# Ternary weight rounding moved to the transposed layout, with group means taken by a block matmul, and the second batch's first projection tiles issued ahead of the first output projection

### Which function is being tuned?

```python
def ternary_quant(w_fp32, g=64):
    w = w_fp32.astype(jnp.bfloat16)
    w_g = w.reshape(-1, g)
    scale = jnp.clip(jnp.mean(jnp.abs(w_g), axis=-1, keepdims=True), 1e-08, None)
    q = jnp.clip(jnp.round(w_g / scale), -1, 1)
    w_hat = (q * scale).reshape(w.shape)
    return w + jax.lax.stop_gradient(w_hat - w)

mod = (_silu(c) @ wmod).reshape(8, 6, 1, -1)          # sa, ca, ga, sb, cb, gb
h = _layernorm(x) * (1 + ca) + sa                     # x: (8, 512, 256) fp32
# attention: proj = h @ w_in.T, split in q, k, v, a, g; per 64 tokens a decayed running sum
# of tanh(k) * v; y = gate * (q_normed * memory) + (1 - gate) * v
x = x + ga * (y @ w_out.T)                            # w_in (1280, 256), w_out (256, 256)
h = _layernorm(x) * (1 + cb) + sb
gate, up = split(h @ ternary_quant(w_gate_up).T)      # w_gate_up (2048, 256)
hn = rms_norm(silu(gate) * up)
x = x + gb * (hn @ ternary_quant(w_proj).T)           # w_proj (256, 1024)
```

### What was edited?

The unit of the ternary work is now 1,024 columns (six units, `UNITS`: four of w_gate_up and two of w_proj), and it is done with the weights already transposed. For each unit TensorE transposes the fp32 weights into two banks (`turn_unit`); ScalarE rounds them to bf16 and takes twice the magnitude (`round_unit`); TensorE multiplies this by a 128 x 128 matrix of two blocks of 0.5/64, which leaves in every place the mean of its group (`mean_unit`); ScalarE copies that out as bf16 (`scale_unit`); VectorE makes the signed ternary value less the weight (`ternary`, five operations); TensorE adds the weight back by two matmuls with the identity per bank (`sum_unit`); and ScalarE stores the sum (`store_unit`). The group sums of VectorE, the comparison of w_proj against a broadcast scale, GpSimd's multiplication, ScalarE's widening of the scales and the last VectorE addition are gone. The largest scale is gathered by 32 small matmuls (`gather_scales`). The first eight projection tiles of batch 1 now come before the output projection of batch 0, the last two behind it; the order of the VectorE, ScalarE and TensorE work of the first two batches is rearranged to match, and the load of batch 1's tokens goes ahead of that of w_proj. The pattern of batches 2 to 7 is as before.

```diff
+        block_mean = sb("block_mean", [P, P], bf16)
...
+        UNITS = (0, 2, 1, 3, 4, 5)
+        def unit_raw(u, k):
+            n = UNITS[u]
+            at = n * WUNIT + k * S if n < 4 else WU + k * HID + (n - 4) * S
+            return wraw[:, at:at + S].bitcast(bf16)
+        def unit_space(at):
+            return hidden_all[:, at // (6 * S), at % (6 * S):at % (6 * S) + S].bitcast(bf16)
+        w_bf = [unit_space(at * S) for at in (0, 1, 2, 3, 8, 9)]
+        wmag = [unit_raw(u, 0) for u in range(4)] + [unit_space(at * S) for at in (10, 11)]
+        wscale = [unit_raw(u, 1) for u in range(6)]
+        def unit_target(u, k):
+            n = UNITS[u]
+            if n < 4:
+                return wguT[:, k, 4 * n * P:4 * (n + 1) * P]
+            first = 4 * (n - 4) + 2 * k
+            return wprojT[:, first:first + 2, :].rearrange("p t d -> p (t d)")
...
+        TERN_AT, SUM_AT = (1, 3), (3, 5)
+        TARGET_BANKS = (turn, turn, rows, rows, rows, rows)
...
             sp.dma_start(wraw[:, 0:WU].rearrange("p (n m) -> p n m", m=D),
                          w_gate_up.rearrange("(n p) m -> p n m", p=P)).then_inc(wu_in, 16)
+            sp.dma_start(x_all[:, 1], x[1].rearrange("(n p) m -> p n m", p=P)).then_inc(x_in[1], 16)
             sp.dma_start(wraw[:, WU:].rearrange("p (n m) -> p n m", m=HID),
                          w_proj.rearrange("(n p) m -> p n m", p=P)).then_inc(wp_in, 16)
             sp.dma_start(wout[:, :, :], w_out.rearrange("(n p) m -> p n m", p=P)).then_inc(wout_in, 16)
-            for b in range(1, B):
+            for b in range(2, B):
...
+            pool.memset(block_mean[:, :], 0.0).then_inc(blocks_ok, 1)
+            for g in range(P // GROUP):
+                at = slice(g * GROUP, (g + 1) * GROUP)
+                pool.wait_ge(blocks_ok, g + 1)
+                pool.memset(block_mean[at, at], 0.5 / GROUP).then_inc(blocks_ok, 1)
...
-            pool.wait_ge(large_p, 1)
-            pool.tensor_tensor(mag_p, mag_p, gscale[:, NG_U:].unsqueeze(2).to_broadcast([P, NG_P, GROUP]),
-                               ALU.mult).then_inc(large_p, 1)
...
-            def round_weights(dst, src, done):
-                act.activation(dst, src, ACT.Copy).then_inc(done, 1)
-
-            def doubled(dst, w):
-
-
-                act.activation(dst, wb[:, w], ACT.Abs, scale=2.0).then_inc(doubled_ok, 1)
-
-            def spread_scales(q):
-                act.activation(wtern[q].rearrange("p (g e) -> p g e", e=GROUP),
-                               gscale[:, q * NQ:(q + 1) * NQ].unsqueeze(2).to_broadcast([P, NQ, GROUP]),
-                               ACT.Copy).then_inc(scale_spread, 1)
+            def round_unit(u, banks):
+                act.wait_ge(wraw_ps, u + 1)
+                for k in range(2):
+                    act.activation(w_bf[u][:, k * S:(k + 1) * S], banks[k][:, :], ACT.Copy).then_inc(wbf_ok, 1)
+                act.wait_ge(wbf_ok, 2 * u + 2)
+                act.activation(wmag[u], w_bf[u], ACT.Abs, scale=2.0).then_inc(wmag_ok, 1)
+            def scale_unit(u, banks):
+                act.wait_ge(wmean_ps, u + 1)
+                for k in range(2):
+                    ins = act.activation(wscale[u][:, k * S:(k + 1) * S], banks[k][:, :], ACT.Copy)
+                ins.then_inc(wscale_ok, 1)
+            def store_unit(u):
+                act.wait_ge(wsum_ps, u + 1)
+                for k in range(2):
+                    ins = act.activation(unit_target(u, k), TARGET_BANKS[u][k][:, :], ACT.Copy)
+                ins.then_inc(wT_ok, 1)
...
-            def weight_banks(n0, n1):
-                for i in range(n0, n1):
-                    n = WEIGHT_BANKS[i]
-                    act.wait_ge(wT_ps, i + 1)
-                    src = rows[i % 2][:, :].bitcast(bf16).rearrange("p (t k) -> p t k", k=P)
-                    if n < 4:
-                        dst = wguT[:, :, 4 * n * P:4 * (n + 1) * P].rearrange("p c (t k) -> p t c k", k=P)
-                        src = src.rearrange("p (t c) k -> p t c k", c=NC)
-                    else:
-                        dst = wprojT[:, 4 * (n - 4):4 * (n - 3), :].rearrange("p t (c k) -> p t c k", k=P)
-                        src = src.rearrange("p (t c) k -> p t c k", c=NC)
-                    act.activation(dst, src, ACT.Copy).then_inc(wT_ok, 1)
...
-            act.wait_ge(wu_in, 16)
-            for n in range(2):
-                w = weights(2 * n * NQ, 2 * NQ)
-                round_weights(wb[:, w], wraw[:, w], wbu_ok)
-            projections(0)
+            act.wait_ge(cols_ok, 2)
+            take_projection_scales(0)
+            for n in range(NM):
+                evacuate(0, n)
+                if n == 3:
+                    round_unit(0, rows)
+                elif n == 6:
+                    round_unit(1, rows)
             mod_rows(2)
-            act.wait_ge(wp_in, 16)
-            round_weights(wb[:, WU:], wraw[:, WU:], wbp_ok)
-            act.wait_ge(wbp_ok, 1)
-            act.wait_ge(gscale_ok, 4)
             query_ms(0)
-            doubled(wmag[:, weights(QUARTERS[0] * NQ, NQ)], weights(QUARTERS[0] * NQ, NQ))
+            scale_unit(0, ring[2:4])
+            scale_unit(1, ring[0:2])
             modulate1(1)
-            spread_scales(QUARTERS[0])
+            round_unit(2, ring[2:4])
             act.wait_ge(wout_ps, 1)
             act.activation(woutT[:, :, :].rearrange("p c m -> p (c m)"), ring[0][:, :], ACT.Copy, scale=0.5).then_inc(woutT_ok, 1)
+            scale_unit(2, rows)
+            round_unit(3, turn)
             query_widen(0)
-            for q in QUARTERS[1:]:
-                doubled(wmag[:, weights(q * NQ, NQ)], weights(q * NQ, NQ))
-                spread_scales(q)
-            doubled(wtern_p[:, :], slice(WU, WU + WP))
-            weight_banks(0, 1)
+            take_projection_scales(1)
+            for n in range(8):
+                evacuate(1, n)
+            scale_unit(3, rows)
+            for n in range(8, NM):
+                evacuate(1, n)
+            store_unit(0)
+            act.wait_ge(gc_ok, 2)
+            act.wait_ge(peaks_ps, 2)
+            round_unit(4, rows)
+            store_unit(1)
+            scale_unit(4, rows)
+            act.wait_ge(cols_ok, 2 + NC)
+            act.activation(now_f[:, 0:2 * NC], cols_f[:, 0, 0:2 * NC], ACT.Copy).then_inc(nowf_first, 1)
+            act.wait_ge(nowf_first, 1)
+            act.wait_ge(t2_ps, 1)
+            for h in range(NC):
+                modulate_half(h, h2, h2_hi, now_f, h2_act)
+            round_unit(5, rows)
+            scale_unit(5, rows)
+            store_unit(2)
+            store_unit(3)
             act.wait_ge(cols_ok, 2 + NC + 1)
-            take(now_f, cols_f, 0, nowf_ok)
-            projections(1, 0)
-            weight_banks(1, 2)
+            act.activation(now_f[:, 2 * NC:], cols_f[:, 0, 2 * NC:], ACT.Copy).then_inc(nowf_ok, 1)
+            act.wait_ge(nowf_ok, 1)
...
-            def group_scales(first, count):
-
-                g = slice(first, first + count)
-                link(dve.tensor_reduce(gsum[:, g], groups(wb, first, count), AX.X, ALU.add, apply_absolute_value=True))
-                link(dve.tensor_scalar(gscale[:, g], gsum[:, g], 1.0 / GROUP, None, ALU.mult))
-                dve.tensor_scalar(gscale[:, g], gscale[:, g], SCALE_MIN, None, ALU.max).then_inc(gscale_ok, 1)
-
-            def signed_ternary(mag, w, dst):
-
-                link(dve.scalar_tensor_tensor(mag.bitcast(i32), wb[:, w].bitcast(i32), SIGNS, mag.bitcast(i32),
+            def ternary(u):
+                w, mag, scl = w_bf[u], wmag[u], wscale[u]
+                dve.wait_ge(wscale_ok, u + 1)
+                link(dve.tensor_scalar(scl, scl, SCALE_MIN, None, ALU.max))
+                link(dve.tensor_tensor(mag, mag, scl, ALU.is_gt))
+                link(dve.tensor_tensor(mag, mag, scl, ALU.mult))
+                link(dve.scalar_tensor_tensor(mag.bitcast(i32), w.bitcast(i32), SIGNS, mag.bitcast(i32),
                                               ALU.bitwise_and, ALU.bitwise_or))
-                link(dve.tensor_tensor(mag, mag, wb[:, w], ALU.subtract))
-                dve.tensor_tensor(dst, mag, wb[:, w], ALU.add).then_inc(tern_ok, 1)
-
-            def ternary_quarter(i):
-                q = QUARTERS[i]
-                w = weights(q * NQ, NQ)
-                dve.wait_ge(doubled_ok, i + 1)
-                dve.wait_ge(scale_spread, i + 1)
-                link(dve.tensor_tensor(wmag[:, w], wmag[:, w], wtern[q], ALU.is_gt))
-                link(dve.tensor_tensor(wmag[:, w], wmag[:, w], wtern[q], ALU.mult))
-                signed_ternary(wmag[:, w], w, wtern[q])
-                dve.wait_ge(tern_ok, i + 1)
+                dve.tensor_tensor(mag, mag, w, ALU.subtract).then_inc(tern_ok, 1)
...
-                    if first and m == 0:
-                        ternary_quarter(3)
                     if first and m == LN_AT:
                         first_ln(following)
```

(257 more changed lines are left out.)

47 lines of the change are left out of this document (20 added, 27 removed).

### Where does the old version spend its time?

One profiled execution on the slowest core, in us unless ns is written; L12 is line 12 of the kernel. 1 busy time (PEld: TensorE's weight loads), 2 busy tenths in 40 slices (PEclk: granted clock), 3 DMA queues, 4 the chain that ended last, 5 costly groups with the idle time before them and its releaser, 6 DMA issues.

```text
span 441.1 us, 6877 instructions
## 1 busy us (share of the span) xinstructions
PE 392.0 (89%) x2309; PEld 243.5 (55%) x2309; DVE 377.0 (85%) x823; ACT 229.1 (52%) x367; POOL 111.4 (25%) x162
## 2 busy tenths in 40 slices
PE   2897367875999999999999999999999999999997
PEld 0534243441694548553865477446855585547656
DVE  3989999799888898889888998799878977798874
ACT  1688634554525772386427651755267624770460
POOL 1031803034022231305040604050313212140300
PEclk9899559699899999999999999999999999999999
DMA  8992020000001000100010001000010001000011
GB/s 270 373 311 97 0 96 2 1 0 0 1 2 48 1 0 1 48 0 0 0 48 0 0 0 48 0 0 0 0 48 0 0 1 50 0 0 1 3 46 48
DMA packets 13554, 17.02 MB, mean 39 GB/s; under 512 B 457, under 2 KB 12257, under 8 KB 13281
## 3 DMA queue, kind: packets, MB, share of 16 engines
q1 hardware_dynamic: 13536, 16.80, 11.4%
HBM read 12.59 MB, written 4.21 MB: 38 GB/s over the span
## 4 chain that ended last, share of the span: by engine, by line
PE 59%; DVE 25%; issue 9%; ACT 3%; DMA 1%; POOL 1%; POOLq 0%; SPq 0%; DVEq 0%; ACTq 0%
PE ring L1086 18%; PE ring L1133 14%; PE rows L1149 10%; PE ring L1116 5%; PE ring L1142 5%; PE turn L1055 3%; DVE wraw L757 3%; PE rows L1096 2%; DVE hidden_all L764 2%; DVE gsum L835 2%; DVE stats L643 1%; DMA recur<-in_L_attn_w_in_dram 1%; PE turn L1106 1%; ACT hidden_all L500 1%; DVE recur L715 1%
## 5 line engine op out<-in xcount | busy, mean ns | idle before, releaser
L1133 PE MATMUL ring<-ffn_in,wguT 128*128 128x512 f16 x512 | 117.4, 383 | 12.1 <-DVE wraw L757 10.3
L1133 PEld LDWEIGHTS ring<-ffn_in,wguT 128*128 128x128 bf16 x512 | 49.1, 99 | 75.4 <-ACT wraw L494 11.8
L1086 PE MATMUL ring<-h_hi,win_hi 128*128 128x512 f16 x160 | 61.6, 385 | 1.1 <-DVE h_lo L674 1.0
L1086 PE MATMUL ring<-h_lo,win_hi 128*128 128x512 f16 x160 | 61.4, 384 | 0.0
L1086 PE MATMUL ring<-h_hi,win_lo 128*128 128x512 f16 x160 | 61.4, 384 | 0.0
L494 ACT ACTIVATE wraw<-ring,now_f 128x512 f32<-128x512 f32 x64 | 43.9, 686 | 28.0 <-PE ring L1133 28.0
L757 DVE SCALAR_TENSOR_TENSOR wraw<-ring,now_f,wraw 128x512 f32<-128x512 f32 x64 | 47.4, 741 | 10.5 <-PE ring L1133 9.4
L1149 PE MATMUL rows<-wprojT,hidden_all 128*128 128x256 bf16 x480 | 56.3, 273 | 0.0
L1149 PEld LDWEIGHTS rows<-wprojT,hidden_all 128*128 128x128 f16 x480 | 46.4, 98 | 7.3 <-DVE hidden_all L764 2.2
L500 ACT ACTIVATE hidden_all<-wraw 128x512 f16<-128x512 f32 x64 | 40.0, 625 | 12.8 <-DVE wraw L757 12.8
L764 DVE TENSOR_TENSOR hidden_all<-wraw,hidden_all 128x512 f16<-128x512 f32 x64 | 44.8, 700 | 0.9
(11 more groups left out here) (175 smaller groups left out, 664.1 us busy)
## 6 DMA issues: line engine op xcount, KB each, us to landing
x_all<-in_L_attn_x_dram SPq DMA_DIRECT2D x8, 512.0 KB, 10.1
out_dram<-x_all SPq DMA_DIRECT2D x7, 512.0 KB, 2.9
wraw<-in_L_ffn_w_gate_up_dram SPq DMA_DIRECT2D x1, 2048.0 KB, 14.1
gates<-gate_rows_dram SPq DMA_DIRECT2D x2, 1024.0 KB, 5.0
ffn_in<-in_L_wmod_dram SPq DMA_DIRECT2D x3, 512.0 KB, 8.7
recur<-in_L_attn_w_in_dram SPq DMA_DIRECT2D x1, 1280.0 KB, 6.4
wraw<-in_L_ffn_w_proj_dram SPq DMA_DIRECT2D x1, 1024.0 KB, 16.0
wprojT<-in_L_attn_w_out_dram SPq DMA_DIRECT2D x1, 256.0 KB, 9.5
```

Source lines behind the costliest of these rows:

```text
L1086: mm = pe.matmul(ring[n % 4][:, :], w, r[:, h, :], start=(k == 0), stop=(k == 5))
L1133: mm = pe.matmul(ring[2 * ((m + 1) % 2) + which][:, :], wguT[:, h, at:at + P], r[:, h, :], start=(k == 0), stop=(k == 3))
```

### What were the times without the change?

| What | Value |
|---|---|
| median of 3 runs | 442.1 us (440.88 to 442.6) |
| profiled execution, its own time | 443.58 us |
| profiled execution, span | 441.1 us |
| TensorE (PE) matmul, busy | 392.0 us (89%) |
| VectorE (DVE) busy | 377.0 us (85%) |
| ScalarE (ACT) busy | 229.1 us (52%) |
| GpSimd (POOL) busy | 111.4 us (25%) |
| chain that ended last, by engine | PE 59%, DVE 25%, issue 9%, ACT 3% |

### What was expected?

VectorE was taken to set the pace in the first part, TensorE from about 150 us. About 15.6 us removed, at most 4.2 and 2.8 added, net about 9; less some 2 of waits, about 7 gained: 435 us, range 428 to 442.

### Faster or slower?

Run time went up by 2.6%.

The changed kernel is slower: 452.62 us median (451.86 to 454.23) against 441.49 us (four runs of each), a ratio of 1.0259 (95% interval 1.0224 to 1.0293), 11.1 us by the medians. Its profiled execution has a span of 452.1 us against 441.1, 11.0 us more; it is the slowest of the four executions of the changed kernel (454.23 us).

What follows compares the result with a forecast made beforehand.

Steps and rivals of the forecast that it cites:

- VectorE would have about 9 us less to do: First part of the run: VectorE loses about 15.6 us of work and gets back at most 4.2 and 2.8.
- The small scale operations: VectorE work on the scales in the first part, predicted to go away: an estimate of 2 us.
- the clamp: New VectorE operation on 1,024 values per unit, taken as at most 0.69 us each, at most 4.2 us in all.
- nothing would change from about 150 us on: From about 150 us TensorE is full (48.95 of 50 us), so the first part's gain or loss passes whole to the end.
- 2 us of waits would be lost, so that 7 of the 9 arrive: First part: some 2 us subtracted from VectorE's saving of about 9, leaving about 7 us gained.
- ScalarE's bank copies: First part: six copies of 0.69 us per unit, 25 us in all, where ScalarE was busy 6.48 and 4.02 of 10.
- the wait of the query scaling: First part: the query scaling may wait for TensorE; no size of its own was given.
- The wait of batch 0's recurrence for its tiles: First part: the recurrence, formerly hidden behind the group sums, must wait for its projection tiles, an estimate of 2 us.
- The way to the other side: First part: VectorE waits some 2 us for each of six units, 12 against 9, about 445 us; slower 0.13.

### Why was the prediction wrong?

The main cause: what the change took from VectorE it made into a chain across TensorE and ScalarE, and the end of this chain, on which the first hidden tile (gate times up) waits, had been put behind work that was not yet needed. From the end of the second layer norm's low parts (its result is kept as a high and a low fp16 part) to the first hidden tile the kernel before took 8.2 us and the changed one 20.1. With the gather of the largest scale early and the last weight unit behind the stores of the two before it, the same arithmetic took 7.2 us there, and the kernel 440.34 us against 452.62, a gain of 12.3 us; the first of these moves alone gained 8.0 us and the second alone 3.9.

- That VectorE would have about 9 us less to do was right: its busy time fell from 377.0 to 366.6 us. The small scale operations, put at an estimate of 2 us, came to 2.0 us in the kernel before, and the clamp to 0.43 us for each of six units, below the bound of 0.69. In part the agreement is luck: 2.8 of the 10.4 us are a term that the sum did not have. An addition of 128x8 values took 3.01 us in the kernel before and ended together with GpSimd's multiplication of the w_proj scales (65.67 to 69.28 us); in the changed kernel, without that multiplication, it took 0.17.
- That nothing would change from about 150 us on, so that the first part's gain or loss passes whole to the end, was right: the first hidden tile came 11.5 us later, the last of the eight 11.0, and the span was 11.0 us longer.
- That 2 us of waits would be lost, so that 7 of the 9 arrive, is the step that failed. It read VectorE's 9.91 busy of 10 us as the mark of an engine that stays the limit once work is taken from it, and gave ScalarE's bank copies and the wait of the query scaling, which it listed, no time of their own. From 20 us after the start to the first hidden tile VectorE had 9.9 us less to do and stood idle 27.25 us in place of 5.82, 21.4 us more; the difference is the 11.5 us. Up to the end of the low parts VectorE had 8.7 us less to do (51.56 us in place of 60.25) and arrived at the same time, 85.7 us against 85.9: TensorE's work there grew from 46.43 to 53.07 us and ScalarE's from 40.77 to 45.44, and VectorE had new waits for the two, 8.3 us in all: 3.3 us for the transposed modulation, 1.9 and 1.1 for v and the decay of batch 0, 1.3 for the query scaling, 0.7 for the output projection. The wait of batch 0's recurrence for its tiles, put at an estimate of 2 us, is among them with 3.0 (1.9 + 1.1). Behind that came the loss: 9.4 us for the gathered scales, 1.0 and 2.4 for the two steps that pass the peak (the largest scale) on.
- That ScalarE would bear 25 us of bank copies was mis-sized a little: 36 copies at about 0.60 us are 21.6 us. Their sum was not what hurt, since ScalarE's busy time rose by 3.9 us in all. What hurt was where they stand: one pair of banks takes the last unit's raw weights, its means, and the sums of two other units, and between each use and the next stands a copy of 1.09 us by ScalarE, behind the raw weights also the making of the magnitudes, 1.06 us.
- The way to the other side that the prediction named, with a chance of 0.13, was that VectorE waits some 2 us for each of six units, 12 us in all. It had the sign right and the place wrong: for the means of the six units VectorE waited 0.4 us, once. That the three waits behind the low parts come to 12.8 us (9.4 + 1.0 + 2.4), near the 12, is luck. They came in one stretch, where the order of the work could be read from the diff: the gather of the scales is the last thing ahead of the gate and up tiles, and the powers of two that scale the hidden values, which VectorE had made by 71 us in the kernel before, wait for it.
- The projection tiles ahead of the output projection, of which the prediction said only that the query scaling might wait for TensorE (1.3 us), were the good half of the change: with them put back behind it, the rest as in the changed kernel, it took 459.10 us, 6.5 us more; the tiles then ended at 80.60 us in place of 75.60.

The clock took part, as a consequence. In the changed kernel TensorE was busy 4.04 of 10 us from 80 to 90 us, its granted clock was 0.57 from 90 to 100, and the first eight gate and up matmuls took 3.43 us, the next eight 1.74. With 27 matmuls whose result nobody reads in its three waits the first eight took 1.75, and 3.9 us of the stretch were given back, a third of what it had grown by. With the early gather alone the first eight still took 3.42 us, and the stretch was 11.4 us in place of 20.1, so most of the loss is not the clock's. The Trainium skill, page "TensorE: Matmul & The Clock Gate", Part 1, says that the array runs at 1.2 or 2.4 GHz and that activity is what lifts the lower one; the two durations, 3.43 and 1.74 us, nearly two to one, agree. VectorE's order was no cause: with 4.9 us of recurrence work moved ahead of its wait for the scales the kernel took 453.21 us, against 452.62.

The Trainium skill, page "Trainium Kernel Development and Optimization", Best Practices, has it that consistent bubbles can mean that SBUF or PSUM ran out. This trace agrees for two waits of the stretch in question: TensorE stood 1.2 us ahead of each of the two sums, on a pair of banks that ScalarE had yet to read. The longest wait there was of another kind: TensorE stood 4.4 us ahead of the last unit's mean for the magnitudes, which ScalarE made only behind its four instructions for h2 (82.1 to 84.8 us) and the rounding (1.09 us), which stood before them in its order. With the last unit moved to two free banks and behind the stores, together with the early gather, the stretch was 7.2 us.

What stays open: the repaired order is only 0.4% faster than the kernel before (ratio 0.9964, 0.9936 to 0.9991) although VectorE has some 10 us less to do. Its profile shows VectorE busy 51.49 of 63.9 us up to the low parts, with the changed kernel's new waits as they were (3.2 us for the modulation, 1.9 and 1.1 for v and the decay, 1.3 for the query scaling, 0.7 for the output projection). So the repair took away the loss behind the low parts, but not the reason why the work saved ahead of them gained nothing; which of these waits could be shortened was not tried.

### What carries over to other kernels?

An engine that is busy 99% of a stretch, as VectorE was here from 40 to 50 us, gives its saved time back only if the engines that take over the work can deliver it no later; list for each moved value who needs it first, and follow its new path through every in-order queue to that reader. Here a scalar that decides when ScalarE may start was left at the end of such a path, behind weights that TensorE first reads 41 us later (their mean ran at 87.4 us, the down projection began at 128.7). A change that moves work off the full engine should come with the order of the others redone, latest-needed work last, and with separate banks for chains that need not wait for each other.

### What did the runs show of the hardware?

Executions of the same instructions differed ahead of any edit: the output projection of batch 0 began at 69.28 us in the changed kernel and at 66.93 us with the matmuls that nobody reads, the first of which stands at 80.5 us. The two part at TensorE's clock: the eight transposes of the third unit, from about 44 us, took 1.94 us in the one and 1.09 in the other. In the changed kernel the granted clock from 50 to 60 us was 0.66 and the first six matmuls of batch 1's projection took the low rate; with the early gather it was 0.83 there, again ahead of the edit. Differences of some 2 us between single profiles of these kernels ahead of an edit are therefore not put down to the edit.
